# Attention B: a ring of five PSUM banks for cosines, two banks for half-angle parts, another order of parts on TensorE

**Trace summary.** The page is one execution under the profiler, slowest core; times in us unless marked ns, Lnnn a source line. Parts: engine busy times, 40 slices in busy tenths (PEclk is TensorE's granted clock), DMA queues, the critical chain, the costliest instruction groups (busy, mean ns, idle before and its releaser), DMA issues. The chain is left out here.

```text
span 3264.8 us, 29767 instructions; the slowest of 8 cores (3257.4 to 3264.8 us)
## 1 busy us (share of the span) xinstructions
PE 2296.8 (70%) x10916; PEld 872.6 (27%) x10980; DVE 2591.2 (79%) x3044; ACT 2353.2 (72%) x2086; POOL 891.1 (27%) x244
## 2 busy tenths in 40 slices
PE   4699999896636667666676666766666676666756
PEld 3233333443402222222222122222222222122213
DVE  3887787265769898898988989899898998989833
ACT  1166666400248898898988979889798988989881
POOL 0100000000100615426153352623516244261500
PEclk8799999898857888888888888888888888888877
DMA  2000000100110000000000000000000000000001
GB/s 65 22 16 16 11 16 11 30 1 15 55 42 10 1 10 1 10 10 0 10 1 10 10 0 10 1 10 10 1 10 1 10 4 7 10 1 0 1 0 38
DMA packets 28240, 39.76 MB, mean 12 GB/s; under 512 B 5824, under 2 KB 23104, under 8 KB 28096
## 3 DMA queue, kind: packets, MB, share of 16 engines
q1 hardware_dynamic: 28096, 37.86, 4.2%
HBM read 27.68 MB, written 9.96 MB: 12 GB/s over the span
## 5 line engine op out<-in xcount | busy, mean ns | idle before, releaser
L1396 POOL TENSOR_TENSOR ab_f<-ab_f 128x4096 f32<-128x4096 f32 x120 | 841.5, 7013 | 1323.1 <-DVE ab_neg L1323 1323.1
L1260 PE MATMUL ab_psX<-ab_f,ab_per_right 128*128 128x512 f32 x768 | 459.6, 683 | 295.9 <-ACT ab_f L1426 295.9
L1318 DVE TENSOR_SCALAR ab_f<-ab_psC 128x1024 f32<-128x1024 f32 x512 | 589.9, 1213 | 26.1 <-PE ab_sums L1272 13.2
L1332 DVE TENSOR_TENSOR ab_f<-ab_psC,ab_f 128x1024 f32<-128x1024 f32 x512 | 581.9, 1214 | 0.5
L1435 ACT ACTIVATE ab_f<-ab_f 128x2048 f32<-128x2048 f32 x256 | 487.9, 1906 | 1.0
L1230 PE MATMUL ab_psC<-ab_qs,ab_ks 97*128 97x512 bf16 (+1 forms) x1024 | 345.3, 435 | 201.1 <-DVE ab_f L1318 126.0
L1412 ACT ACTIVATE ab_f<-ab_f 128x4096 f32<-128x4096 f32 x128 | 451.4, 3604 | 0.4
L1444 ACT ACTIVATE ab_f<-ab_f 128x4096 f32<-128x4096 f32 x128 | 450.7, 3603 | 0.3
L1230 PE MATMUL ab_psC<-X 97*128 97x512 bf16 (+1 forms) x1024 | 336.7, 426 | 155.3 <-DVE ab_f L1318 122.0
L430 DVE TENSOR_REDUCE aa_pmax<-aa_ps 128x1 f32<-128x512 f32 (+3 forms) x640 | 357.1, 606 | 92.0 <-PE aa_ps L550 56.5
L1426 ACT ACTIVATE ab_f<-ab_psX 128x512 f32<-128x512 f32 x384 | 229.6, 598 | 267.1 <-PE ab_psX L1261 265.6
(11 more groups left out here) (187 smaller groups left out, 2251.0 us busy)
## 6 DMA issues: line engine op xcount, KB each, us to landing
f_ew<-in_expert_w SPq DMA_DIRECT2D x4, 1024.0 KB
aa_q<-parts_a_q SPq DMA_DIRECT2D x32, 96.0 KB
aa_k<-parts_a_k SPq DMA_DIRECT2D x32, 96.0 KB
parts_b_q<-pb_part SPq DMA_DIRECT2D x24, 128.0 KB
parts_b_k<-pb_part SPq DMA_DIRECT2D x24, 128.0 KB
X<-in_x SPq DMA_DIRECT2D x4, 512.0 KB, 7.9
parts_a_q<-pa_part SPq DMA_DIRECT2D x24, 64.0 KB, 2.0
parts_a_k<-pa_part SPq DMA_DIRECT2D x24, 64.0 KB, 2.0
```

The lines of the kernel that those rows point to most:

```text
L1260: nc.tensor.matmul(psX[:], per_right[:], f[:, i, c:c + BANK], start=True, stop=False)
L1318: nc.vector.tensor_scalar(place_of(n), psC[n % PSC][:], CLIP, -CLIP, ALU.min, ALU.max).then_inc(c_taken, 1)
L1332: nc.vector.tensor_tensor(place_of(n), psC[n % PSC][:], place_of(n), ALU.mult).then_inc(c_taken, 1)
L1396: nc.gpsimd.tensor_tensor(flat(2 * p, 2 * p + 1), flat(2 * p, 2 * p + 1), flat(2 * p, 2 * p + 1), ALU.mult).then_inc(squared, 2)
```

**Old kernel.**

| | us |
|---|---|
| median of 3 runs | 3291.8 |
| the profiled execution, its own time | 3266.89 |
| span of its slowest core | 3264.8 (cores 3257.4 to 3264.8) |
| VectorE busy | 2591.2 (79%) |
| ScalarE busy | 2353.2 (72%) |
| TensorE busy | 2296.8 (70%) |
| GpSimd busy | 891.1 (27%) |
| mean granted TensorE clock, share of full | 0.86 |
| start of GpSimd's first square for the cosines of head 1 | 1066.81 |
| the same for head 15 | 3002.05 |

**Computes.**

```python
q = _l2norm(to_heads(q)); k = _l2norm(to_heads(k)); v = to_heads(v)
cos = jnp.einsum('bhsd,bhtd->bhst', q, k)
g_dist = jnp.arccos(jnp.clip(cos, -1.0 + EPS, 1.0 - EPS))
attn_score = (1.0 + g_dist) ** (-3.2)
n_r = jnp.sum(attn_score, axis=-1)
n_c = jnp.sum(attn_score, axis=-2)
k_tilde = (n_r ** -1.0)[..., :, None] * attn_score * (n_c ** -1.0)[..., None, :]
probs = k_tilde / jnp.maximum(jnp.sum(k_tilde, axis=-1, keepdims=True), 1e-12)
out = jnp.einsum('bhst,bhtd->bhsd', probs, v)
```

**Modification.** The cosines' PSUM, three tensors of two banks each, becomes one tensor of five banks; the banks of all units follow each other round it, so every fifth unit lies over the ring's end and VectorE takes it in two instructions. TensorE waits for each bank of a unit by itself, and for numerators finishes one bank before the next. The bank that is freed becomes a second one for half-angle parts, and a part waits for the logarithm of the part before the last. TensorE's order of parts, cosines and products in the second half of a head is another. The column sums ncol lie in SBUF instead of PSUM, and the reciprocal goes into vst directly instead of by a copy.

```diff
@@ -45,7 +45,7 @@
 POWER = -3.2
 PAIRS = NT // 2
 BY_PE = (5, 7, 9, 11, 13, 15)
-PSC = 3
+RING = 5
 ONE8, TWO8 = 0x38, 0x40
 
 
@@ -1163,11 +1163,12 @@
                 u = sb("ab_u", [P, P], ctx=ctx)
                 least = sb("ab_least", [P, OWN_TILES], ctx=ctx)
                 rsum = sb("ab_rsum", [P, OWN_TILES], ctx=ctx)
-                psC = [ps(f"ab_psC{i}", [P, UNIT], ctx=ctx) for i in range(PSC)]
-                psX = ps("ab_psX", [P, BANK], ctx=ctx)
+                ncol = sb("ab_ncol", [P, NT], ctx=ctx)
+                psC = ps("ab_psC", [P, RING, BANK], ctx=ctx)
+                psX = [ps(f"ab_psX{i}", [P, BANK], ctx=ctx) for i in range(2)]
                 sums = ps("ab_sums", [P, 4, P], ctx=ctx)
                 acc, psT = sums[:, 0, :], sums[:, 1, :]
-                ncol, rcol = sums[:, 2, 0:NT], sums[:, 3, 0:NT]
+                rcol = sums[:, 2, 0:NT]
                 u_view = psT.rearrange("p (j e) -> p j e", j=OWN_TILES)
                 two8 = two[:].bitcast(mybir.dt.float8e4)
                 neg8 = neg[:].bitcast(mybir.dt.float8e4)
@@ -1181,14 +1182,22 @@
                 f_ready = sem("f_ready")
                 scale_steps, scaled, pv_done = sem("scale_steps"), sem("scaled"), sem("pv_done")
                 acc_copied, u_turned, out_steps = sem("acc_copied"), sem("u_turned"), sem("out_steps")
-                n_loads, out_links, scale_links = 16 * (len(q_runs) + len(k_runs)), 4, 2
+                n_loads, out_links, scale_links = 16 * (len(q_runs) + len(k_runs)), 4, 1
 
                 def number(head, kind, n):
 
                     return (2 * head + (kind == "numerators")) * n_units + n
 
+                def bank_of(unit, a):
+                    return (2 * unit + a) % RING
+
+                def pieces(unit):
+
+                    first = bank_of(unit, 0)
+                    return [(0, 2, psC[:, first:first + 2, :])] if first + 1 < RING else [(0, 1, psC[:, first:, :]), (1, 2, psC[:, 0:1, :])]
+
                 def place_of(n):
-                    return f[:, n // per_tile, n % per_tile * UNIT:(n % per_tile + 1) * UNIT]
+                    return f[:, n // per_tile, n % per_tile * UNIT:(n % per_tile + 1) * UNIT].rearrange("p (a n) -> p a n", n=BANK)
 
                 def flat(first, last):
                     return f[:, first:last + 1, :].rearrange("p a t -> p (a t)")
@@ -1219,21 +1228,21 @@
                     @block.tensor
                     def _(pe):
                         def unit(head, kind, n):
-                            if number(head, kind, n) >= PSC:
-
-                                before = n - PSC if n >= PSC else max(m for m in range(n_units) if m % PSC == n) - n_units
-                                pe.wait_ge(c_taken, number(head, kind, before) + 1)
-                            out = psC[n % PSC]
+                            this = number(head, kind, n)
                             i, q0 = n // per_tile, n % per_tile * UNIT
                             rows = K1 if kind == "cosines" else K2
-                            for c in range(0, UNIT, BANK):
-                                last = nc.tensor.matmul(out[:, c:c + BANK], ks[head % 2][0:rows, i * P:(i + 1) * P],
-                                                        qs[head % 2][0:rows, q0 + c:q0 + c + BANK], start=True, stop=kind == "cosines")
-                            if kind == "numerators":
-
-                                for c in range(0, UNIT, BANK):
-                                    last = nc.tensor.matmul(out[:, c:c + BANK], two8, neg8[:, i, q0 + c:q0 + c + BANK],
-                                                            start=False, stop=True)
+                            for a in range(2):
+                                back = 3 - a
+                                out = psC[:, bank_of(this, a), :]
+                                if this >= back:
+
+                                    pe.wait_ge(c_taken, this - back + 1)
+                                cols = ds(q0 + a * BANK, BANK)
+                                last = nc.tensor.matmul(out, ks[head % 2][0:rows, i * P:(i + 1) * P],
+                                                        qs[head % 2][0:rows, cols], start=True, stop=kind == "cosines")
+                                if kind == "numerators":
+
+                                    last = nc.tensor.matmul(out, two8, neg8[:, i, cols], start=False, stop=True)
                             last.then_inc(c_ready, 1)
 
                         def cosines(head, p, some=range(per_pair)):
@@ -1256,9 +1265,10 @@
                             i, c = bank_parts[k]
 
                             pe.wait_ge(arctaned, head * PAIRS + i // 2 + 1)
-                            pe.wait_ge(part_logged, head * n_bank_parts + k)
-                            nc.tensor.matmul(psX[:], per_right[:], f[:, i, c:c + BANK], start=True, stop=False)
-                            nc.tensor.matmul(psX[:], minus_one[:], neg8[:, i, c:c + BANK], start=False,
+                            if head > 0 or k > 1:
+                                pe.wait_ge(part_logged, head * n_bank_parts + k - 1)
+                            nc.tensor.matmul(psX[k % 2][:], per_right[:], f[:, i, c:c + BANK], start=True, stop=False)
+                            nc.tensor.matmul(psX[k % 2][:], minus_one[:], neg8[:, i, c:c + BANK], start=False,
                                              stop=True).then_inc(part_ready, 1)
 
                         def products(head, p):
@@ -1277,18 +1287,24 @@
                             cosines(0, p)
                         for h in range(H):
                             more = h + 1 < H
+
+                            def next_cosines(p, some):
+                                if more and p < PAIRS:
+                                    cosines(h + 1, p, some)
+
                             for p in range(PAIRS):
                                 numerators(h, p)
-                            minus_half_angle(h, 0)
+                            for k in range(3):
+                                minus_half_angle(h, k)
+                            next_cosines(0, [0, 1])
                             for p in range(PAIRS):
-                                minus_half_angle(h, 3 * p + 1)
-                                if more:
-                                    cosines(h + 1, p, range(PSC))
-                                minus_half_angle(h, 3 * p + 2)
+                                minus_half_angle(h, 3 * p + 3)
                                 products(h, p)
-                                minus_half_angle(h, 3 * p + 3)
-                                if more:
-                                    cosines(h + 1, p, range(PSC, per_pair))
+                                minus_half_angle(h, 3 * p + 4)
+                                next_cosines(p, [2])
+                                minus_half_angle(h, 3 * p + 5)
+                                next_cosines(p, [3])
+                                next_cosines(p + 1, [0, 1])
 
                             pe.wait_ge(acc_copied, h + 1)
                             pe.wait_ge(out_steps, h * out_links)
@@ -1315,7 +1331,9 @@
                             for n in range(p * per_pair, (p + 1) * per_pair):
 
                                 dve.wait_ge(c_ready, number(head, "cosines", n) + 1)
-                                nc.vector.tensor_scalar(place_of(n), psC[n % PSC][:], CLIP, -CLIP, ALU.min, ALU.max).then_inc(c_taken, 1)
+                                for a, b, cosine in pieces(number(head, "cosines", n)):
+                                    last = nc.vector.tensor_scalar(place_of(n)[:, a:b, :], cosine, CLIP, -CLIP, ALU.min, ALU.max)
+                                last.then_inc(c_taken, 1)
 
                         def pair_signs(head, p):
 
@@ -1329,7 +1347,9 @@
                             for n in range(p * per_pair, (p + 1) * per_pair):
 
                                 dve.wait_ge(c_ready, number(head, "numerators", n) + 1)
-                                nc.vector.tensor_tensor(place_of(n), psC[n % PSC][:], place_of(n), ALU.mult).then_inc(c_taken, 1)
+                                for a, b, numerator in pieces(number(head, "numerators", n)):
+                                    last = nc.vector.tensor_tensor(place_of(n)[:, a:b, :], numerator, place_of(n)[:, a:b, :], ALU.mult)
+                                last.then_inc(c_taken, 1)
 
                         def half_angles(head, run):
                             first, last = runs[run][0], runs[run][-1]
@@ -1344,8 +1364,8 @@
                             link = Linked(dve, scale_steps, (head * PAIRS + p) * scale_links)
 
                             dve.wait_ge(f_ready, head * NT + 2 * p + 2)
+                            nc.vector.reciprocal(vst[:, tiles, HD], ncol[:, tiles])
                             link(nc.vector.reciprocal(rcol[:, tiles], ncol[:, tiles]))
-                            link(nc.vector.tensor_copy(vst[:, tiles, HD], rcol[:, tiles]))
```

(2 more changed lines are left out.)

**Effect.** Change in run time: -1.6%.

The changed kernel takes 3241.5 us (median of 4 runs, 3238.1 to 3244.8) against 3294.9 us for the kernel before (4 runs, 3289.9 to 3299.4): ratio 0.9838, 95% interval 0.9818 to 0.9858, or 53.4 us less.

What follows compares the result with a forecast made beforehand. Square and sign instruction were taken to bound a pair in attention B at 9.30 us. Net 3.8 us a head over 15 heads, 57 us, plus 8 us for the last head made 65 us: about 3228, shaded to 3232 us (3208 to 3266).

Steps and rivals of the forecast that it cites:

- The floor, and what the loop gives: Attention B's pair loop: square and sign exclude each other, at least 9.30 us a pair; only 3.0 us a head is gained.
- The first pair: At a head's first pair VectorE's 1.84 us idle for ScalarE goes, taken as 1.3 us; cuts cost 0.5 us a head.
- The forecast had the lower clock in its slower case: At TensorE's lower clock a unit's second half comes late: 0.1 us on each of 1024 units, 3330 us; chance slower 0.08.
- The two banks: In attention B, two half-angle banks and the earlier parts take nearly all of ScalarE's 267.1 us of waiting for parts.
- The last head: Attention B's last head has no cosines beside it, its powers wait only for parts: 8 us of 16.7 us gained.

**Why the prediction came near in its sum and was wrong in two of its steps.**

Predicted were 3232 us (3208 to 3266), measured 3241.5 us; a gain of 60 us, measured 53.4 us.

**The main cause.** The kernel got faster because TensorE now makes the half-angle parts ahead of the cosine units that wait for VectorE's clips, so that ScalarE's last power of a head no longer comes late. The order, with three pairs of banks, one half-angle bank and the column sums in SBUF, gave a ratio of 0.9764 (0.9678 to 0.9849); with it the seven distances between a head's GpSimd squares go from 68.2 to 65.15 us, the whole of what the changed kernel shows there. With the second half-angle bank taken away from the changed kernel the ratio stayed at 0.984. TensorE and ScalarE of core 2 before, at the wide gap of a head whose sixth square started at 2080.51:

```profile
2081.56 1.03 PE L1230 MATMUL ab_psC<-ab_qs,ab_ks 96*128 96x512 bf16 x2 [2.14 <-DVE ab_f L1318]
2082.39 1.91 PE L1260 MATMUL ab_psX<-ab_f,ab_per_right 128*128 128x512 f32 x2
2084.10 0.63 PE L1261 MATMUL ab_psX<-ab_neg,ab_minus_one 128*128 128x512 fp8e4 x1
2084.52 1.60 PE L1230 MATMUL ab_psC<-ab_qs,ab_ks 96*128 96x512 bf16 x6
2085.96 1.02 PE L1260 MATMUL ab_psX<-ab_f,ab_per_right 128*128 128x512 f32 x2
```

```profile
2084.76 0.60 ACT L1426 ACTIVATE ab_f<-ab_psX 128x512 f32<-128x512 f32 x1 [2.65 <-PE ab_psX L1261]
2087.24 0.60 ACT L1426 ACTIVATE ab_f<-ab_psX 128x512 f32<-128x512 f32 x1 [1.88 <-PE ab_psX L1261]
```

TensorE stands for 2.14 us before a cosine unit that needs VectorE's clip, the next part comes behind it and the last one behind three more units, and ScalarE waits for both, so its last power ended 9.3 us after the start of the sixth square. In the changed kernel it ends 5.2 us after it. The lower clock has a share in that wait (the part behind the idle time takes 1.91 + 0.63 us, the one after it 1.02 + 0.38), and it was not taken out by itself in the kernel before.

**The floor, and what the loop gives: right.** The prediction said that the square (7.01 us) and the sign instruction (2.29 us) exclude each other, that a pair of tiles therefore costs 9.30 us whatever ScalarE does, and that only the excess of the last pair counts, 3.0 us a head. All distances are 9.30 or 9.31 us after the change, 3.06 us a head less, 46 us in all. The size is a little lucky: the prediction read one gap of 12.30 us, while the wide gap is 11.99 us on average and two others of a head add the rest. With GpSimd squaring only half of its tiles the distance came to 7.16 us and the kernel to 0.931 of the kernel before, and sign instructions went from a mean of 3.8 back to 2.29 us. The Trainium skill, "SBUF — State Buffer", section "Who interferes with whom", has the rule that of a VectorE instruction in a 2-port mode and a GpSimd instruction the one that issues first holds the ports they share to its end, and the other is blocked fully; the trace agrees: the sign instruction that started at 2061.72 under a square that ran until 2063.15 ended at 2065.30, 2.15 us after it.

**The first pair: wrong, in sign.** The prediction took 0.8 us a head off the stretch from a head's last square to the next one's first: VectorE's wait for ScalarE (1.3 us) less 0.5 us for units cut in two at the end of the ring. The wait did go (2.29 us a head on average, more than I took), and a cut costs 0.08 us as estimated. But waits for TensorE came in for it. The step that failed is that nothing else would wait there. VectorE waits 1.25 us for the first products instead of 0.85, 1.70 us for cosine units and 0.37 us for numerators, so the stretch got 0.5 us longer, 70.0 to 70.5 us, where 69.2 was forecast: 1.3 us a head, 19 us. The main reason is TensorE's clock. With two banks a part waits for an earlier logarithm, so TensorE is done with the first four parts early and idles 3.95 us ahead of the products (3.44 us on average), and after that it runs at the lower of its two levels at first (granted clock 0.71 over 11 us from there, where the kernel before had 1.00). Forty small matmuls in that idle time brought the products from 1.08 back to 0.64 us, the waits for cosine units to 0.18 us, the stretch to 68.2 us. The Trainium skill, "TensorE: Matmul & The Clock Gate", section "What's actually happening", says that the slow clock is the default and that activity releases it; these two runs are an instance. The forecast had the lower clock in its slower case, as a delay on every unit of numerators and cosines; VectorE's wait for numerators was only 5.8 us over the kernel, and what cost time was the first pair.

**The two banks: wrong, without much effect on the sum.** The prediction said that two banks and the earlier parts take nearly all of ScalarE's 267 us of waiting for parts. 217 us are left on core 2, and with one bank it is 211 us. What keeps them is the floor itself: TensorE makes parts between cosine units that wait for VectorE, and VectorE waits for the squares. With GpSimd squaring only half of its tiles, and two banks, ScalarE of core 2 waited 17 us for parts over the whole kernel. The second bank gains time only where no cosines stand beside the parts.

**The last head: right in cause, too small.** 8 us were taken; the stretch to its sums fell from 123.9 to 110.7 us, 13.2 us. ScalarE's waits for parts there fell from 12.9 to 1.7 us on core 2 (7.1 us with one bank), so nearly all of them were on the path, and the prediction sized the term too small by taking half of an average head's 16.7 us.

So 3.06 us x 15 and 13.2 us, less 0.5 us x 14, are 52 us of the 53.4 measured. That the forecast came near is in part luck: the last head gave 5 us more and the first pair 19 us less than forecast, and the forecast time had been shaded by 4 us (its 65 us taken from 3291.8 are 3227, not the 3228 it states).

**Open.** With one half-angle bank, the ring of five is 24 us slower from the first to the last square than three pairs of banks; 7 us are the cut units in that stretch (0.5 us x 14, an estimate). The low clock of the first products is not the rest: with one bank and the ring they took 0.64 us at a granted clock of 1.00. What the rest is stays open; with two banks, the ring and the forty small matmuls the stretch was as short as with three pairs of banks. The kernel before's own order was not tried with the ring, nor the column sums in SBUF by themselves.

**What to carry to other kernels.**

Before pricing a wait, look whether another pair of instructions already sets the distance: where a GpSimd instruction and a VectorE instruction follow each other with exactly each other's duration between, everything that waits beside them is free down to their sum. On an in-order engine that serves two consumers, put the work that a busy consumer needs next (here the parts) ahead of the work that must wait for the other consumer to free a buffer (here the cosine units); the order was worth 2%, the second buffer nothing. And when work on TensorE is moved earlier, look at the idle time that it leaves behind: filling the 3.95 us ahead of the products gave 2.3 us a head, as much as the whole wait that had been removed (2.29 us).

**What the runs showed of the hardware that was not expected.**

- Making TensorE do 40 useless matmuls (2.40 us) per head saved 32 us from the first to the last square, by keeping its clock at the higher level for the products and parts behind them.
- After 3.95 us without a matmul the next ones took 1.08 us, after 1.71 us (and 40 small ones before) 0.64 us for the same sixteen. In the kernel before, two 512-column matmuls took 1.03 us after 2.14 us without one, where the same two took 0.60 us a little earlier.
- A sign instruction that meets a running square isn't slowed in proportion: it ends 2.15 us after the square, however early it started (4.43 us for one that started 2.3 us before the square's end, 3.58 us for one that started 1.4 us before it; all 105 such instructions on core 2 of the changed kernel do).
